# Output projection of four batches placed between the steps of the attention's drain, in a fused cross-attention kernel

## Chip, cores and metric
One core of one Trainium2 chip runs the kernel. The metric is the device time of one execution in microseconds (us); less is better. Engines are called PE (TensorE), DVE (VectorE), ACT (ScalarE), POOL (GpSimd) and SP (SyncE, which issues most DMAs).

## What is computed
A cross-attention layer with 20 heads of 32 over 32 batches of 256 queries (width 640) and 256 context rows (width 1024), of which the last 8 are "ip" keys with their own weights, mask and softmax. All in float32:

```
q, k, v       = x @ w_q, ctx[:, :-8] @ w_k, ctx[:, :-8] @ w_v
k_ip, v_ip    = ctx[:, -8:] @ w_k_ip, ctx[:, -8:] @ w_v_ip
attn          = softmax(q k^T / sqrt(32)) v + softmax(q k_ip^T / sqrt(32) + mask(boxes)) v_ip
out           = attn @ w_out + b_out + x
```

## The kernel before
Each float32 operand of a projection is split into a leading part (hi, rounded to the fast matmul type) and the rest (lo); `three_passes` (L749) multiplies hi*hi, hi*lo and lo*hi for every 128-row block and accumulates them in PSUM. A projection of one item is thus 15 matmuls (5 blocks) or 24 (8 blocks).

Every engine runs its own hand-written program; semaphores tie them together. `sweep` (L152) calls `period(b, ...)` once per batch and once more with b = 32 and cur false. A period has ten steps s. In step s PE first computes the scores of the unit that lies `SCORES_LAG` = 4 steps back (a unit is one chunk of four heads for 128 queries), then pieces of projections from the table `WORK`, the transposed scores of a chunk (lag 7, two halves), the transposed shifts (lag 6) and the values (lag 8). DVE takes the maximum of a unit's scores (L681), ACT the exponentials (L516, four calls with a running sum) and the logarithm of the sums, POOL the shifts (L426 to L435), which PE transposes (L837) and DVE copies into `stacked` (L699); the exponentials of the transposed scores (L562) times v give the attention (L821), which ACT copies (L551) and SP stores to `attn_dram`. There is one PSUM buffer for scores and one for transposed scores; the projections use `acc`, a ring of three banks, which ACT and DVE read (L500, L656, L659) and DVE frees (`acc_free`).

POOL splits the next batch's x and ctx (`split_x`, `split_ctx`, L379 to L389) in steps 3 to 9 of each batch but the last (`SPLITS`). SP loads both in step 0.

The period with b = 32 is the drain: four units of scores, the rest of three chunks and the values of four are left, spread over its steps 0 to 6, and no projection. In the last batch SP has loaded w_out (L342). In the drain's steps 0 to 4 ACT and DVE split one of its rows each into the memory of w_q (L539, L719); in step 5 SP loads the attention of batch 0 from `attn_dram` (L351) and its residual (L354), and ACT and DVE split the attention (`attn_leading` L568, `attn_rest` L726).

Then a second sweep runs the output stage, `out_period` per batch: four groups (two blocks of 128 queries, two halves of 320 columns) of 15 matmuls into four PSUM areas made of `scores` and `scoresT`; SP loads attention and residual ahead (L366, L370), POOL adds the bias to the residual (L445), DVE adds PSUM and residual (L742), ACT issues the store (L577).

Each engine works its instructions in program order, so a wait holds back all that stands behind it.

Of the kernel before, what the change touches and what calls it, by code (L numbers as in the profile page):

```python
# [30 lines left out]
P = 128  # L31
# [12 lines left out]
def decoupled_cross_attention(nc, x, boxes, w_q, w_k, w_v, w_k_ip, w_v_ip, w_out, b_out, x_cols, ctx_cols, ip_cols,  # L44
                              grid, ident, key_rows, out):
    B, S, D = x.shape
# [115 lines left out]

    def first(b):
        return isinstance(b, int) and b == 0
# [7 lines left out]
    with ExitStack() as held:  # L172
# [10 lines left out]
        wq_hi, wq_lo = sb("wq_hi", [P, DB, D], F32R), sb("wq_lo", [P, DB, D], F32R)  # L183
        wk_hi, wk_lo = sb("wk_hi", [P, CB, D], F32R), sb("wk_lo", [P, CB, D], F32R)
        wv_hi, wv_lo = sb("wv_hi", [P, CB, D], F32R), sb("wv_lo", [P, CB, D], F32R)
# [14 lines left out]
        with nc.sbuf_tensor("spare", [P, SPARE], F32) as spare:  # L200
# [16 lines left out]
        wo_hi, wo_lo = wq_hi, wq_lo  # L217
        wo_stage = ([ctx_in[:, 1, :, :].rearrange("p n s -> p (n s)")[:, n * D:(n + 1) * D] for n in range(3)]
                    + [x_in[:, 0, :, :].rearrange("p n s -> p (n s)")[:, n * D:(n + 1) * D] for n in range(2)])
        attn_in = [ctx_in[:, n, 0:DB, :].rearrange("p c q -> p (c q)") for n in range(2)]  # L220
        attn_hi = [xT_hi[:, n, :, :].rearrange("p c q -> p (c q)") for n in range(2)]
        attn_lo = [xT_lo[:, n, :, :].rearrange("p c q -> p (c q)") for n in range(2)]
        residual = [spare[:, n * QB * D:(n + 1) * QB * D].rearrange("p (t d) -> p t d", t=QB) for n in range(2)]
        out_sb = [spare[:, n * QB * D:(n + 1) * QB * D].rearrange("p (t d) -> p t d", t=QB) for n in range(2, 4)]
# [7 lines left out]
        out_acc = ([scores[:, 2 * n:2 * n + 2, :].rearrange("p h k -> p (h k)")[:, 0:HALF] for n in range(2)]  # L232
                   + [scoresT[:, 2 * n:2 * n + 2, :].rearrange("p h k -> p (h k)")[:, 0:HALF] for n in range(2)])
# [47 lines left out]
        wo_in, wo_hi_done, wo_split = sem("wo_in"), sem("wo_hi_done"), sem("wo_split")  # L281
        attn_loaded = [sem(f"attn_loaded{i}") for i in range(2)]
        res_loaded = [sem(f"res_loaded{i}") for i in range(2)]
        attn_hi_done, attn_split, res_ready = sem("attn_hi_done"), sem("attn_split"), sem("res_ready")
# [3 lines left out]
        def in_blocks(t):  # L288
            return t.rearrange("(t p) d -> p t d", p=P)

        with nc.Block() as block:
            @block.sync
            def _(sp):
# [19 lines left out]
                def period(b, turn, prev, cur):  # L313
                    for s in range(STEPS):
# [23 lines left out]
                        if last(b) and s == 1:  # L338

                            sp.wait_ge(acc_full, item_number(b, ORDER[0]))  # L340
                            for n in range(DB):
                                sp.dma_start(wo_stage[n], w_out[n * P:(n + 1) * P, :]).then_inc(wo_in, 16)  # L342

                        if last(b) and s == 9:
                            sp.wait_ge(kip_copied, CHUNKS * B)
                            sp.dma_start(bias_sb[:, :], b_out.unsqueeze(0).to_broadcast([P, D])).then_inc(bias_in, 16)
                        if not cur and s == 5:
# [400 lines left out]
            def _(pe):  # L748
# [142 lines left out]
                def out_period(b, odd, prev, cur):  # L891
                    if not cur:
                        return
# [73 lines left out]
```

## Time and profile before

| | us |
|---|---|
| median of 3 runs (2104.03 to 2105.18) | 2104.75 |
| the profiled run | 2103.77 |
| its span in the trace | 2102.0 |
| PE busy in it | 2049.1 |
| ACT / DVE / POOL busy | 1238.7 / 1178.3 / 682.3 |
| HBM traffic | 135 GB/s mean over the DMA engines |

The profile is one execution. Its page has the busy share of each engine in 40 slices of 52.5 us, with the clock granted to PE in tenths of full speed; the trace answers with tables of stretches, the chain of waits that ended last, instructions in order of time, and groups of instructions by line. "Idle before" is the time in which an engine had nothing to do ahead of an instruction, with what released it. A busy PE is not PE at its peak, since matmuls overlap; the starts of matmuls one after the other give their rate.

### The profile page before, as it was taken

How to read it: one execution, taken by the hardware profiler on the slowest of the kernel's cores; microseconds unless marked ns; L12 is line 12 of the kernel's file. 1: busy time of each engine (PE TensorE's matmuls, PEld its weight loads, DVE VectorE, ACT ScalarE, POOL GpSimd, SP SyncE). 2: the span in 40 equal slices, each digit the busy share in tenths (PEclk: the TensorE clock that was granted, in tenths of full speed). 3: DMA queues.
4: the chain of work that ended last, by engine and by line, in shares of the span. 5: the costliest groups of instructions: out<-in, count | busy, mean ns of one | idle time of the engine just before them, and what ended most of it. 6: DMA issues, size and time to landing. Idle time of an engine off the chain costs nothing.

```text
span 2102.0 us, 52021 instructions
## 1 busy us (share of the span) xinstructions
PE 2049.1 (97%) x16888; PEld 1905.2 (91%) x16888; DVE 1178.3 (56%) x2629; ACT 1238.7 (59%) x4084; POOL 682.3 (32%) x1448
## 2 busy tenths in 40 slices
PE   6899999999999999999999999999999999799999
PEld 6799999989999989999989999989999998699999
DVE  7655555555555555555555565555555665333333
ACT  6366666666666666666666666666666666311110
POOL 4333333333333333333333333333333331233332
PEclk9899999999999999999999999999999999699999
DMA  8567777767777777777767777767777777466665
GB/s 271 120 119 119 120 122 122 122 117 119 120 120 118 122 124 122 120 120 119 120 115 121 122 122 119 120 108 119 116 115 115 115 119 118 140 222 223 221 224 188
DMA packets 172246, 284.72 MB, mean 135 GB/s; under 512 B 13968, under 2 KB 116496, under 8 KB 167728
## 3 DMA queue, kind: packets, MB, share of 16 engines
q1 hardware_dynamic: 163248, 260.23, 66.7%
q10 hardware_dynamic: 8704, 20.97, 2.5%
q8 instruction: 135, 2.21, 0.5%
q14 instruction: 159, 1.30, 0.3%
HBM read 112.72 MB, written 42.60 MB: 74 GB/s over the span
## 4 chain that ended last, share of the span: by engine, by line
PE 94%; DVE 3%; ACT 1%; issue 1%; DMA 1%; SPq 0%; POOL 0%; DVEq 0%; ACTq 0%
PE acc L756 57%; PE pv L821 8%; PE scores L852 7%; PE scoresT L867 7%; PE scores L756 7%; PE scoresT L756 7%; PE scoresT L837 2%; DVE wk_lo L611 1%; ACT scores L516 1%; DVE neg_max L681 0%; DVE wv_lo L611 0%; DMA stacked<-qk 0%; DMA spare<-in_L_xattn_w_k_ip_dram 0%; DVE wq_lo L611 0%; DMA ctx_in<-attn_dram 0%
## 5 line engine op out<-in xcount | busy, mean ns | idle before, releaser
L516 ACT ACTIVATE scores<-scores,neg_max 128x248 f32<-128x248 f32 x1280 | 563.1, 440 | 332.8 <-DVE neg_max L681 332.2
L562 ACT ACTIVATE probsT<-scoresT 128x1024 f32<-128x1024 f32 x320 | 331.1, 1035 | 189.9 <-PE scoresT L867 189.8
L426 POOL TENSOR_TENSOR shift<-neg_max,logs 128x8 f32<-128x8 f32 x320 | 64.9, 203 | 1123.9 <-ACT logs L529 1016.5
L756 PE MATMUL acc<-cT_hi,wk_hi 128*128 128x248 f32 (+1 forms) x1320 | 373.6, 283 | 16.0 <-DVE wk_lo L611 14.2
L681 DVE TENSOR_REDUCE neg_max<-scores 128x4 f32<-128x992 f32 x320 | 377.3, 1179 | 0.0
L756 PE MATMUL acc<-cT_lo,wk_hi 128*128 128x248 f32 (+1 forms) x1320 | 368.0, 279 | 0.0
L756 PE MATMUL acc<-cT_hi,wk_lo 128*128 128x248 f32 (+1 forms) x1320 | 367.8, 279 | 0.0
L756 PE MATMUL acc<-wv_hi,cT_hi 128*128 128x320 f32 x1056 | 334.3, 317 | 2.3 <-DVE v L631 2.2
L756 PE MATMUL acc<-wv_hi,cT_lo 128*128 128x320 f32 x1056 | 326.9, 310 | 0.0
L756 PE MATMUL acc<-wv_lo,cT_hi 128*128 128x320 f32 x1056 | 326.9, 310 | 0.0
L756 PEld LDWEIGHTS acc<-cT_hi,wk_hi 128*128 128x128 f32 x1320 | 251.7, 191 | 31.1 <-issue 25.3
L516 ACT ACTIVATION_READ_ACCUMULATOR scores<-scores,neg_max 128x1 f32 x1280 | 260.3, 203 | 0.0
L756 PEld LDWEIGHTS acc<-cT_lo,wk_hi 128*128 128x128 f32 x1320 | 252.1, 191 | 0.0
L756 PEld LDWEIGHTS acc<-cT_hi,wk_lo 128*128 128x128 f32 x1320 | 251.6, 191 | 0.0
L703 DVE TENSOR_REDUCE sums<-ip_shifted 128x4 f32<-128x32 f32 x320 | 59.6, 186 | 341.8 <-ACT ip_shifted L521 340.4
L756 PE MATMUL acc<-xT_hi,wq_hi 128*128 128x256 f32 x800 | 233.5, 292 | 4.2 <-DVE v L631 4.2
L756 PE MATMUL acc<-xT_hi,wq_lo 128*128 128x256 f32 x800 | 227.2, 284 | 0.0
L756 PE MATMUL acc<-xT_lo,wq_hi 128*128 128x256 f32 x800 | 227.2, 284 | 0.0
L756 PEld LDWEIGHTS acc<-wv_hi,cT_hi 128*128 128x128 f32 x1056 | 199.1, 189 | 28.8 <-issue 25.9
L852 PE MATMUL scores<-stacked 96*128 96x256 f32 x1280 | 207.9, 285 | 15.3 <-issue 7.0
L867 PE MATMUL scoresT<-stacked 128*128 128x256 f32 x1280 | 207.6, 285 | 3.3 <-ACT probsT L562 3.3
L699 DVE CAST stacked<-scoresT 32x1024 fp32r<-32x1024 f32 x160 | 194.8, 1217 | 21.5 <-PE scoresT L837 16.0
(73 smaller groups left out, 4205.6 us busy)
## 6 DMA issues: line engine op xcount, KB each, us to landing
stacked<-qk SPq DMA_DIRECT2D x480, 256.0 KB, 6.3
ctx_in<-in_ctx_cols_dram SPq DMA_DIRECT2D x32, 1024.0 KB, 6.0
x_in<-in_x_cols_dram SPq DMA_DIRECT2D x32, 640.0 KB, 8.4
attn_dram<-attnT SPq DMA_DIRECT2D x160, 128.0 KB, 4.3
ctx_in<-attn_dram SPq DMA_DIRECT2D x32, 640.0 KB, 6.9
spare<-in_x_dram SPq DMA_DIRECT2D x32, 640.0 KB, 5.3
out_dram<-spare ACTq DMA_DIRECT2D x32, 640.0 KB, 6.9
spare<-in_L_xattn_w_k_ip_dram SPq DMA_DIRECT2D x8, 320.0 KB, 7.5
```

What stands on the lines that cost most here:

```text
L426: nc.gpsimd.tensor_tensor(shift[:, r, :, :], neg_max[:, r, :, :], logs[:, r, :, :], ALU.subtract).then_inc(shift_step, 1)
L516: ins = nc.scalar.activation(scores[:, h, 0:TEXT], scores[:, h, 0:TEXT], ACT.Exp, bias=neg_max[:, r, 0, h:h + 1], accum_out=sums[:, r, 0, ...
L562: nc.scalar.activation(probsT[:, t, :, :], scoresT[:, :, :], ACT.Exp).then_inc(probsT_done, 1)
L611: nc.vector.tensor_tensor(split_row(n, 1), stage(n), split_row(n, 0).bitcast(F32), ALU.subtract) \
L681: nc.vector.tensor_reduce(neg_max[:, r, 0, :], scores[:, :, 0:TEXT], AX.X, ALU.max, negate=True).then_inc(max_done, 1)
L699: nc.vector.tensor_copy(stacked[ROWS:P, stack_slot(ct, c), :, 0, :], shiftsT.unsqueeze(1).to_broadcast([DH, HC, S])).then_inc(shifts_in, 1)
L703: nc.vector.tensor_reduce(sums[:, r, 1, :], ip_shifted[:, r, :, :], AX.X, ALU.add) \
L756: mm = nc.tensor.matmul(to, stationary(s_part, n), moving(m_part, n), start=(n == 0 and s_part == 0 and m_part == 0), stop=(n == blocks - ...
L821: mm = nc.tensor.matmul(pv[DH * h:DH * (h + 1), 0:S], v[:, t, col:col + DH], probsT[:, t, h, :], start=(t == 0), stop=(t == QB - 1))
L837: mm = nc.tensor.transpose(shiftsT[:, t * P:(t + 1) * P], shifts[:, t, :].bitcast(F32), ident_sb[:, :])
L852: mm = nc.tensor.matmul(scores[:, h, :], stacked[0:ROWS, slot, h, 0, (u % 2) * P:(u % 2 + 1) * P], stacked[0:ROWS, slot, h, 1, :], start=T ...
L867: mm = nc.tensor.matmul(scoresT[:, h, :], stacked[:, slot, h, 1, t * P:(t + 1) * P], stacked[:, slot, h, 0, :], start=True, stop=True)
```

## The change
The output projection of batches 0 to 3 (`DRAINED` = 4) is issued inside the drain: in each of its steps 0 to 7 PE computes two groups (`project_out`), one ahead of and one behind the attention's own pieces. DVE's eviction (`with_residual`) of the first stands at the end of the step, of the second at the start of the next one, ahead of the maximum. The groups go to the three banks of `acc`, no longer to `scores` and `scoresT`; `groups_since` gives how many groups back a bank was last used. The output stage proper has the 28 batches from 4 on.

w_out is loaded in step 0 of the last batch, into the memory where the next batch's x and ctx would lie, and POOL splits it there in steps 3 to 9. Attention and residuals of the first batches are loaded from step 4 of the last batch on; batches 0 and 1 use memory of the query and key weights that the last batch has finished with (`early`), the others the memory of w_v (`late`). ACT and DVE split the attention of batch 0 in the last batch's step 6, of batches 1 to 4 in the drain's steps 0, 2, 4 and 6. POOL adds the bias in the drain's steps 0, 1, 3, 5 and 7. SP issues the stores in place of ACT, behind the next residual's load; the last batch is stored in two halves. x (as residual) and out are laid out in DRAM by the host as [batch, partition, 1280]. The sizes and values computed are the same. The core of the diff:

```diff
+        wo_in_rows, wo_hi, wo_lo = wo_rows(x_in, ctx_in), wo_rows(xT_hi, cT_hi), wo_rows(xT_lo, cT_lo)
+
+        early = [[t[:, 0:CHUNKS, n * S:(n + 1) * S] for n in range(2)] for t in (wq_hi, attn_raw, wk_lo)]
+        late = [[wv_lo[:, :, :].rearrange("p n d -> p (n d)")[:, n * DB * S:(n + 1) * DB * S].rearrange(
+            "p (c q) -> p c q", c=CHUNKS) for n in pair] for pair in ((0, 1), (2, 3))]
+        late = [late[0], [late_rows[:, n, :].rearrange("p (c q) -> p c q", c=CHUNKS) for n in range(2)], late[1]]
...
-        out_acc = ([scores[:, 2 * n:2 * n + 2, :].rearrange("p h k -> p (h k)")[:, 0:HALF] for n in range(2)]
-                   + [scoresT[:, 2 * n:2 * n + 2, :].rearrange("p h k -> p (h k)")[:, 0:HALF] for n in range(2)])
+        OUT_BANKS = [g % RING for g in range(8)]
+
+        def out_acc(g):
+
+            return acc[:, OUT_BANKS[g], 0:HALF]
+
...
+    def out_sweep(engine, period):
+
+        period(DRAINED, DRAINED % 2)
+        with engine.Fori(0, (B - 4 - DRAINED) // 2) as i:
+            for n in range(DRAINED + 1, DRAINED + 3):
+                period(2 * i + n, n % 2)
+        for b in range(B - 3, B):
+            period(b, b % 2)
+
...
+    def drained(s):
+
+        return s // 2, s // 2 % 2, 2 * (s % 2)
...
+                        if s == 0 and last(b):
+                            sp.wait_ge(acc_full, item_number(b, ORDER[0]))
+                            for n in range(DB):
+                                sp.dma_start(wo_in_rows[n], w_out[n * P:(n + 1) * P, :]).then_inc(wo_in, 16)
                         if s == 7 and cur and not first(b):
                             sp.wait_ge(pv_done, CHUNKS * b)
                             sp.dma_start(v[TAIL:P, 1, :], v_ip_dram[bass.ds(b * IP, IP), :]).then_inc(v_ip_loaded, 16)
+                        if last(b) and s == 4:
+                            sp.wait_ge(acc_full, item_number(b, ("q", 1)) + 1)
+                            load_attention(0, 0)
+                        if last(b) and s == 8:
+                            sp.wait_ge(acc_full, item_number(b, ("q", 3)) + 1)
+                            load_attention(1, 1)
+                            sp.wait_ge(kip_copied, chunk_number(b, 2))
+                            sp.dma_start(bias_sb[:, :], b_out.unsqueeze(0).to_broadcast([P, D])).then_inc(bias_in, 16)
+                        if last(b) and s == 9:
+                            sp.wait_ge(acc_full, item_number(b, ("q", CHUNKS - 1)) + 1)
+                            load_residual(0, 0)
...
+                        if not cur and s == 0:
                             sp.wait_ge(acc_full, item_number(B, ORDER[0]))
-                            sp.dma_start(attn_in[0], attn_dram[0].rearrange("p c q -> p (c q)")) \
-                                .then_inc(attn_loaded[0], 16)
-                            sp.wait_ge(scoresT_done, QB * CHUNKS * B)
-                            sp.dma_start(residual[0], in_blocks(x[0])).then_inc(res_loaded[0], 16)
+                            load_residual(1, 1)
+                            load_attention(2, 0)
+                        if not cur and s == 1:
+                            load_residual(2, 0)
+                            load_attention(3, 1)
+                        if not cur and s in (2, 4, 6):
+                            if s != 4:
+                                load_residual(3 if s == 2 else 4, 1 if s == 2 else 0)
+                            store(s // 2 - 1, (s // 2 - 1) % 2)
+                            if s != 2:
+                                load_attention(s // 2 + 2, s // 2 % 2)
+
+                def load_attention(b, odd):
+
+                    if isinstance(b, int) and b < DRAINED + 2:
+                        for c in (CHUNKS - 2, CHUNKS - 1):
+                            sp.wait_ge(attn_saved[c % 2], saved_count(b, c))
+                    if started(b - 3):
+                        sp.wait_ge(attn_split, b - 1)
+                    sp.dma_start(attn(RAW, b, odd), attn_dram[b]).then_inc(
+                        attn_early[odd] if is_early(b) else attn_loaded[odd], 16)
+
+                def load_residual(b, odd):
+
+                    if started(b - 3):
+                        sp.wait_ge(out_ready, 4 * (b - 1))
+                    sp.dma_start(residual(b, odd), in_groups(x[b])).then_inc(
+                        res_early[odd] if is_early(b) else res_loaded[odd], 16)
+
+                def store(b, odd):
+
+                    sp.wait_ge(out_ready, 4 * (b + 1))
+                    sp.dma_start(in_groups(out[b]), out_sb[odd]).then_inc(out_saved[odd], 16)
...
-                def out_period(b, odd, prev, cur):
-                    if cur and not first(b):
-                        if started(b - 1):
-                            sp.wait_ge(attn_split, b - 1)
-                        sp.dma_start(attn_in[odd], attn_dram[b].rearrange("p c q -> p (c q)")) \
-                            .then_inc(attn_loaded[odd], 16)
-                        if started(b - 1):
-                            sp.wait_ge(out_ready, 4 * (b - 1))
-                        sp.dma_start(residual[odd], in_blocks(x[b])).then_inc(res_loaded[odd], 16)
-
-                sweep(sp, out_period, apart=3, turns=2)
+                def out_period(b, odd):
+                    if not last(b):
+                        load_residual(b + 1, 1 - odd)
+                    store(b - 1, 1 - odd)
+                    if not (isinstance(b, int) and b + 2 >= B):
+                        load_attention(b + 2, odd)
+
+                out_sweep(sp, out_period)
+                odd = (B - 1) % 2
+                for t in range(QB):
+                    sp.wait_ge(out_ready, 4 * (B - 1) + 2 * (t + 1))
+                    sp.dma_start(in_groups(out[B - 1])[:, 2 * t:2 * t + 2, :], out_sb[odd][:, 2 * t:2 * t + 2, :]) \
+                        .then_inc(out_saved[odd], 16)
+                sp.wait_ge(out_saved[1 - odd], 16 * (B // 2))
+                sp.wait_ge(out_saved[odd], 16 * (B // 2 + 1))
...
-                        for kind, n in SPLITS[s] if cur and not last(b) else []:
+                        for kind, n in SPLITS[s] if cur else []:
...
+                        if not cur and s == 0:
+                            pool.wait_ge(bias_in, 16)
+                        if not cur and s in (0, 1, 3, 5, 7):
+                            with_bias((s + 1) // 2, (s + 1) // 2 % 2)
+
+                def with_bias(b, odd):
+
+                    if is_early(b):
+                        pool.wait_ge(res_early[odd], 16)
+                    else:
+                        pool.wait_ge(res_loaded[odd], 8 * (b - odd))
+                    as_rows = residual(b, odd).rearrange("p (t f) d -> p t f d", f=2)
+                    nc.gpsimd.tensor_tensor(as_rows, as_rows, bias_sb.rearrange("p (f d) -> p f d", f=2).unsqueeze(1)
+                                            .to_broadcast([P, QB, 2, HALF]), ALU.add) \
+                        .then_inc(res_ready, 1)
...
+                        if not cur and s in (2, 4, 6):
+                            attn_leading(s // 2 + 1, (s // 2 + 1) % 2)
...
-                        if not cur and s < DB:
-                            if s == 0:
-                                act.wait_ge(wo_in, 16 * DB)
-                                act.wait_ge(acc_full, item_number(B - 1, ("q", 4)) + 1)
-                            nc.scalar.activation(wo_hi[:, s, :], wo_stage[s], ACT.Copy).then_inc(wo_hi_done, 1)
-                        if not cur and s == 5:
+                        if last(b) and s == 6:
                             attn_leading(0, 0)
+                        if not cur and s == 0:
+                            attn_leading(1, 1)
 
...
+                    if started(b - 3):
                         act.wait_ge(out_full, 4 * (b - 1))
-                    nc.scalar.activation(attn_hi[odd], attn_in[odd], ACT.Copy).then_inc(attn_hi_done, 1)
+                    nc.scalar.activation(attn(HI, b, odd), attn(RAW, b, odd), ACT.Copy).then_inc(attn_hi_done, 1)
 
...
-                def out_period(b, odd, prev, cur):
-                    if cur and not first(b):
-                        attn_leading(b, odd)
-                    if prev:
-                        act.wait_ge(out_ready, 4 * b)
-                        act.dma_start(in_blocks(out[b - 1]), out_sb[1 - odd]).then_inc(out_saved[1 - odd], 16)
-
-                sweep(act, out_period, apart=3, turns=2)
-                for slot in range(2):
-                    act.wait_ge(out_saved[slot], 16 * (B // 2))
+                def out_period(b, odd):
+                    if not last(b):
+                        attn_leading(b + 1, 1 - odd)
+
+                out_sweep(act, out_period)
...
+                        if not cur and 1 <= s <= 2 * DRAINED:
+                            ob, odd, n = drained(s - 1)
+                            with_residual(ob, odd, (n + 1,))
...
+                        if not cur and s in (2, 4, 6):
+                            attn_rest(s // 2 + 1, (s // 2 + 1) % 2)
...
-                        if not cur and s < DB:
-                            dve.wait_ge(wo_hi_done, s + 1)
-                            nc.vector.tensor_tensor(wo_lo[:, s, :], wo_stage[s], wo_hi[:, s, :].bitcast(F32),
-                                                    ALU.subtract).then_inc(wo_split, 1)
-                        if not cur and s == 5:
+                        if last(b) and s == 6:
                             attn_rest(0, 0)
+                        if not cur and s == 0:
+                            attn_rest(1, 1)
+                        if not cur and s < 2 * DRAINED:
+                            ob, odd, n = drained(s)
+                            with_residual(ob, odd, (n,))
+
+                def with_residual(b, odd, groups):
+
+                    if groups[0] == 0:
+                        dve.wait_ge(res_ready, b + 1)
+                        if started(b - odd - 1):
+                            dve.wait_ge(out_saved[odd], 8 * (b - odd))
+                    for n in groups:
+                        dve.wait_ge(out_full, 4 * b + n + 1)
+                        nc.vector.tensor_tensor(out_sb[odd][:, n, :], out_acc(4 * odd + n), residual(b, odd)[:, n, :],
+                                                ALU.add) \
+                            .then_inc(out_ready, 1)
...
+                def project_out(b, odd, n):
+
+                    g, t, half = 4 * odd + n, n // 2, n % 2
+                    if first(b) and n == 0:
+                        pe.wait_ge(x_lo_done, len(X_PARTS) * (B + 1))
+                        pe.wait_ge(c_lo_done, len(C_PARTS) * (B + 2))
+                        pe.wait_ge(acc_free, item_number(B, ORDER[0]))
+                    if n == 0:
+                        pe.wait_ge(attn_split, b + 1)
+                    if started(4 * b + n - groups_since(g) + 1):
+                        pe.wait_ge(out_ready, 4 * b + n - groups_since(g) + 1)
+                    three_passes(
+                        out_acc(g),
+                        lambda part, c: attn((HI, LO)[part], b, odd)[:, c, t * P:(t + 1) * P],
+                        lambda part, c: (wo_hi, wo_lo)[part][c][:, half * HALF:(half + 1) * HALF], DB, out_full)
+
...
+                        if not cur and s < 2 * DRAINED:
+                            project_out(*drained(s))
...
+                        if not cur and s < 2 * DRAINED:
+                            ob, odd, n = drained(s)
+                            project_out(ob, odd, n + 1)
...
-                pe.wait_ge(wo_split, DB)
-                pe.wait_ge(exp_done, UNITS * B)
```

## Rows read from the trace of the kernel before

**Rows 1.** The page, 40 slices of the span: PE's busy tenths.

```profile
PE   6899999999999999999999999999999999799999
```

**Rows 2.** Stretches: length, busy us (PE, PEld, DVE, ACT, POOL), granted clock, DMA share, GB/s.

```profile
1760.00:1780.00 20.00, 20.00 (x176) 18.31 (x175) 10.72 (x27) 13.71 (x49) 1.70 (x9) 1.00 0.69 94
1780.00:1800.00 20.00, 12.08 (x69) 7.81 (x67) 11.88 (x26) 13.45 (x45) 2.25 (x12) 0.61 0.43 69
1800.00:1820.00 20.00, 12.78 (x69) 9.20 (x70) 4.67 (x6) 8.47 (x15) 3.47 (x4) 0.54 0.45 153
...
1900.00:2000.00 100.00, 100.00 (x684) 100.00 (x683) 37.22 (x57) 14.00 (x11) 34.52 (x12) 1.00 0.67 229
```

**Rows 3.** The chain of waits: start us, length us, what.

```profile
1766.81 0.48 PE scoresT L867 x4
...
1769.12 0.48 PE scores L852 x4
...
1771.57 1.00 PE pv L821 x16
...
1782.23 1.91 ACT scores L516 x8
...
1814.00 6.65 PE scores L756 x30
1820.65 4.40 PE scoresT L756 x30
...
2097.89 0.49 DVE spare L742
```

**Rows 4.** PE in order of time, drain: start, us, line, idle before.

```profile
1779.90 0.64 PE L852 MATMUL scores<-stacked 96*128 96x256 f32 x4
1780.81 0.39 PE L837 MATMUL scoresT<-ident_sb,shifts 128*32 128x128 f32 x2 [0.26 <-POOL shifts L435]
...
1784.19 1.11 PE L852 MATMUL scores<-stacked 96*128 96x256 f32 x4 [2.00 <-ACT scores L516]
...
1789.76 1.19 PE L852 MATMUL scores<-stacked 96*128 96x256 f32 x4 [1.27 <-ACT scores L516]
```

**Rows 5.** DVE in order of time, start of the drain.

```profile
1780.51 0.42 DVE L659 TENSOR_TENSOR qk<-acc,qk 128x248 fp32r<-128x248 f32 x1 [1.03 <-ACT qk L500]
...
1781.02 1.18 DVE L681 TENSOR_REDUCE neg_max<-scores 128x4 f32<-128x992 f32 x1
...
1782.55 1.22 DVE L699 CAST stacked<-scoresT 32x1024 fp32r<-32x1024 f32 x1
```

**Rows 6.** POOL in order of time, end of the batch before the last.

```profile
1721.63 1.29 POOL L389 TENSOR_TENSOR cT_lo<-ctx_in,cT_hi 128x512 fp32r<-128x512 f32 x1
```

**Rows 7.** DVE in order of time, step 7 of the last batch.

```profile
1764.38 1.18 DVE L681 TENSOR_REDUCE neg_max<-scores 128x4 f32<-128x992 f32 x1
```

**Rows 8.** Groups by line, 1828 to 2095: count, busy us, mean ns, idle before.

```profile
L445 POOL TENSOR_TENSOR spare<-spare,kip 128x1280 f32<-128x1280 f32 x30 | 89.1, 2970 | 176.0 <-DMA spare<-in_x_dram 176.0
...
L726 DVE TENSOR_TENSOR xT_lo<-ctx_in,xT_hi 128x1280 fp32r<-128x1280 f32 x30 | 44.8, 1492 | 64.5 <-ACT xT_hi L568 64.5
L568 ACT ACTIVATE xT_hi<-ctx_in 128x1280 fp32r<-128x1280 f32 x29 | 36.9, 1273 | 218.5 <-DVE spare L742 210.6 <-issue 7.8
L742 DVE TENSOR_TENSOR spare<-scoresT,spare 128x320 f32<-128x320 f32 x60 | 29.4, 490 | 100.1 <-PE scoresT L756 100.1
```

**Rows 9.** DVE and POOL in order of time, a batch of the output stage.

```profile
1860.29 0.49 DVE L742 TENSOR_TENSOR spare<-scoresT,spare 128x320 f32<-128x320 f32 x1 [1.71 <-PE scoresT L756]
...
1866.29 2.98 POOL L445 TENSOR_TENSOR spare<-spare,kip 128x1280 f32<-128x1280 f32 x1 [5.96 <-DMA spare<-in_x_dram]
```

**Rows 10.** The page, DMA issues: queue, count, KB each, us from issue to landing.

```profile
spare<-in_x_dram SPq DMA_DIRECT2D x32, 640.0 KB, 5.3
out_dram<-spare ACTq DMA_DIRECT2D x32, 640.0 KB, 6.9
```

**Rows 11.** DMA busy tenths in 40 slices of 2096 to 2102.

```profile
DMA  0000000000000000000000899999998994000000
```

More of the change, by code:

```diff
@@ L223, in decoupled_cross_attention, with wo_rows @@
-        residual = [spare[:, n * QB * D:(n + 1) * QB * D].rearrange("p (t d) -> p t d", t=QB) for n in range(2)]
-        out_sb = [spare[:, n * QB * D:(n + 1) * QB * D].rearrange("p (t d) -> p t d", t=QB) for n in range(2, 4)]
+        X_NEXT, C_NEXT = B % 2, (B + 1) % 2
+        def wo_rows(x_part, c_part):
+            return ([x_part[:, X_NEXT, :, :].rearrange("p n s -> p (n s)")[:, n * D:(n + 1) * D] for n in range(XR)]
+                    + [c_part[:, C_NEXT, :, :].rearrange("p n s -> p (n s)")[:, n * D:(n + 1) * D]
+                       for n in range(DB - XR)])
@@ new lines, in is_early, with attn, residual @@
+        def is_early(b):
+            return isinstance(b, int) and b < 2
+        def attn(part, b, odd):
+            return (early if is_early(b) else late)[part][odd]
+        HI, RAW, LO = range(3)
+        flat = [t.rearrange("p n s -> p (n s)")[:, 0:QB * D] for t in (x_in[:, 1 - X_NEXT, :, :],
+                                                                       ctx_in[:, 1 - C_NEXT, :, :])]
+        out_sb = [t.rearrange("p (g d) -> p g d", d=HALF) for t in flat]
+        def residual(b, odd):
+            if is_early(b):
+                return out_sb[odd]
+            return late_rows[:, 2 + odd, :].rearrange("p (g d) -> p g d", d=HALF)
@@ L231, in decoupled_cross_attention, with groups_since @@
         shiftsT = scoresT[0:DH, 0, :]
-        out_acc = ([scores[:, 2 * n:2 * n + 2, :].rearrange("p h k -> p (h k)")[:, 0:HALF] for n in range(2)]
-                   + [scoresT[:, 2 * n:2 * n + 2, :].rearrange("p h k -> p (h k)")[:, 0:HALF] for n in range(2)])
+        OUT_BANKS = [g % RING for g in range(8)]
+        def out_acc(g):
+            return acc[:, OUT_BANKS[g], 0:HALF]
+        def groups_since(g):
+            before = [n for n in range(g) if OUT_BANKS[n] == OUT_BANKS[g]]
+            return g - before[-1] if before else g + 8 - max(n for n in range(8) if OUT_BANKS[n] == OUT_BANKS[g])
         W_ROWS = [(w, hi, lo, r) for w, hi, lo, n in (
@@ L337, in period @@
                                              ).then_inc(stack_in[slot], 16)
[L338 to L346, printed above, removed]
@@ L421, in period @@
                             pool.wait_ge(ctx_loaded, 16 * (b + 3))
+                        if s == 2 and last(b):
+                            pool.wait_ge(wo_in, 16 * DB)
                         if got:
@@ L724, in attn_rest @@
                 def attn_rest(b, odd):
                     dve.wait_ge(attn_hi_done, b + 1)
[L726 removed]
+                    nc.vector.tensor_tensor(attn(LO, b, odd), attn(RAW, b, odd), attn(HI, b, odd).bitcast(F32),
+                                            ALU.subtract) \
                         .then_inc(attn_split, 1)
                 sweep(dve, period, apart=1, turns=TURNS)
[L731 to L743 removed]
@@ L745, in _, with out_period @@
-                sweep(dve, out_period, apart=3, turns=2)
+                def out_period(b, odd):
+                    if not last(b):
+                        attn_rest(b + 1, 1 - odd)
+                    with_residual(b, odd, range(4))
+                out_sweep(dve, out_period)
             @block.tensor
@@ L929, in _key_rows, with _rows @@
     return out
+def _rows(a):
+    import numpy as np
+    n, rows, cols = a.shape
+    return np.ascontiguousarray(a.reshape(n, rows // P, P, cols).transpose(0, 2, 1, 3).reshape(n, P, -1))
 def _columns(a):
```

95 lines of the change are left out of this document (41 added, 54 removed).

## The prediction, made before the changed kernel had run

> **What bounds the kernel now.** I read the page's slices first [rows 1]: TensorE (PE) is busy everywhere after the setup except in one slice late in the run. Then the table by stretches [rows 2]: PE fills 1760 to 1780, is busy 12.1 and 12.8 of 20 us in the two stretches from 1780 to 1820 at a granted clock of 0.61 and 0.54, and from 1900 to 2000 is busy without a gap. So there are three stages: 32 batches of projections and attention, a drain in which the last batch's attention is finished, and the output projection. The chain of waits [rows 3] prices the last: its first pair of accumulation groups begins at 1814.00 and takes 6.65 us, each later pair 4.40, and PE's last group ends at 2097.89. That is 128 groups (32 batches, two row blocks, two halves) of 2.20 us. In the drain PE issues the first scores at 1779.90 [rows 4] and then waits between short pieces; no output group is there. The kernel is bound by PE before and after the drain, and by the chain DVE maximum, ACT exponentials, PE scores inside it. What is worth something here is PE time in the drain.
>
> **The move of 16 groups.** Four batches are 16 groups: 16 x 2.20 = 35.2 us of PE work [rows 3] goes between the drain's steps. The output stage keeps 112 groups, 246.4 us. What counts is how long the drain now is. I lay PE's own queue from 1779.90. Per-piece times at full clock: scores and transposed scores 0.48 each, values 1.00 [rows 3], a transposition pair of the shifts 0.39 [rows 4] (its successor starts after about 0.31).
> - Four units of scores (4 x 0.48 = 1.9), three chunks of transposed scores in two halves (6 x 0.48 = 2.9), three transpositions (3 x 0.31 = 0.9), four chunks of values (4 x 1.00 = 4.0): 9.7 us.
> - The groups: 35.2 us. Restarts of a projection behind the values, about 0.1 each by my estimate: 0.4.
> - Together 45.3 us if nothing makes PE wait.
>
> **The waits that are left in the drain.** I follow DVE, ACT and POOL in their program order.
> - Group 0 of batch 0 waits for all three accumulator banks to be free, the last by DVE's low part of the last key projection, which starts at 1780.51 and takes 0.42 [rows 5]. PE is done with its scores at 1780.38, so it stands until about 1781.0: 0.6 us. POOL's split of w_out's last part isn't later: in the batch before, that split (1.29) began at 1721.63 [rows 6], and the corresponding scores came some 4 us after its end.
> - Step 0: PE runs group 0 to 1783.2, the transposition, the values to 1784.6, group 1 to 1786.8. DVE has the maximum (1.18) and, after the transposition, the 1.22 copy into stacked [rows 5], to 1784.8. ACT ends its exponentials where it did (1.91 from 1782.23) [rows 3], and does the leading part of batch 1 (1.27) to 1786.9; DVE subtracts (1.49) to 1788.4 [rows 8]. POOL adds the bias to residual 0 (2.97) between about 1786.1 and 1789.1, behind its shifts of that step. DVE stands before the first eviction until then, evicts twice (0.49 each) [rows 8] to 1790.1, and only then takes the maximum of the next unit, to 1791.3. ACT's exponentials end at 1793.3. PE, which has meanwhile done scores, transposed scores and groups 2 and 3, wants the scores bank at 1792.7: it stands 0.7 us.
> - Step 2 to 3: ACT's leading part of batch 2 fills ACT's wait for the maximum; DVE's rest of batch 2 (1.49) goes ahead of the 1.22 copy, which ends some 0.7 us before PE wants it. The exponentials end at 1798.2, PE wants the bank at 1799.6. No wait. An eviction of batches 2 to 4 also waits for the store two batches back, issued by SP behind the store of a chunk of attention in steps 2, 4 and 6; by my walk they land (6.9) [rows 10] 1 us or more ahead of the first eviction, and PE wants the bank 4 us later still. Steps 4 to 7 have no unit left, and all that PE needs is there 1 us or more early. The banks are a ring of three, so a group waits for one two to five back; the eviction takes 0.49 and the next group lasts 2.20.
> So waits of 1.3 us, between 0 (both covered) and about 8: the four DVE/ACT steps each as long as before (5.5 between 1784.19 and the next scores, [rows 4]) with the added 1.49 and two evictions in front, about 7.5 against 5.9 on PE (4.40 of groups and some 1.5 of its own pieces), is 4 x 1.6 = 6.4 more. I take 1.3, as the walk through the queues gives it. The drain's PE work then ends at 1779.90 + 45.3 + 1.3 = 1826.5.
>
> **Inside the last batch.** w_out is loaded one step earlier in place of the next batch's x and ctx, and POOL splits it as it splits those in each batch; ACT and DVE lose five copies and five subtractions in the drain, hidden now by PE. POOL's splits are covered by PE at full speed in every other batch. Added in step 6: 1.27 on ACT and 1.49 on DVE [rows 8]. DVE's maximum that began at 1764.38 [rows 7] starts near 1766.0, so the exponentials move by 1.5 us, to just where PE wants the bank at 1769.1 [rows 3]: 0.2 us, bounds 0 and 1.5. SP's queue gets four waits before the loads, all for projections already finished, and three transfers of 640 KB and the bias; queued behind them are the copies into stacked of the same batch, wanted at least 3 us after they would land.
>
> **Output stage.** Per batch the same four groups, 1.27 on ACT, 1.49 and 4 x 0.49 on DVE, 2.97 on POOL, all beside 8.80 of PE. Residual: in the trace DVE's last eviction of a batch is at 1860.29 and POOL's bias add on the load that this released runs from 1866.29 to 1869.27 [rows 9], 9.0 us later; the first eviction that needs it comes 8.8 + 2.2 = 11.0 after, and PE needs that bank again only at 15.4. The change keeps this distance. x and out now lie in DRAM with each partition's two rows side by side, the same bytes in fewer pieces, beside 8.80 of PE as well. The stores go from ACT's queue to SP's, behind the residual's load. Cost 0, with that cover; I price its loss below.
> **End.** Behind PE's last group come 0.49 and a store. In the last 6 us of the trace its packets fill 11 of 40 slices, 1.65 us for 640 KB [rows 11]; the change leaves 320 KB for the very last store: 0.8 us less, bounds 0 and 1.
>
> **Sum.** PE's end: 1826.5 + 246.4 + 0.2 = 2073.1 against 2097.89, so 24.8 less, and 0.8 at the end: 25.6. The profiled run took 2103.77 with a span of 2102.0; it would become 2078.2 with a span of 2076.4. Against the median of 2104.75 that is 2079.2.
>
> **Rivals.**
> - The drain's chain sets the pace (DVE in program order: it stands for POOL's bias add, then evicts, then takes the maximum). For it: my margins in steps 1 to 3 are below 1 us, and one late residual moves everything behind it one for one. Against: after step 3 there's no unit. Price: the 6.4 us above less the 0.7 counted, 5.7: 2084.9, between 2082 and 2088.
> - No wait at all: 1.5 less, 2077.7; with the larger saving at the end 2077.
> - The clock. PE's granted clock fell in the drain after idle stretches of 1 to 2 us, and the first pair of output groups took 6.65 where 4.40 is usual [rows 3, 4]: 2.25 for one return. If the two short waits are enough, 4.5: 2083.7. Against: full clock up to 1780 in spite of small gaps [rows 2]. The Trainium skill (TensorE: Matmul & The Clock Gate, section HAM oscillation) has idle gaps of PE lower its clock and busy stretches restore it; by that rule filling the drain removes the loss, and what it leaves is a question of the two gaps, 4.5 us by the row.
> - Slower: the output stage becomes bound by the residual. Place: SP's queue, which now carries the stores as well. A load lands 5.3 us after issue, a store 6.9 [rows 10]. The bias add ends 9.0 after the release and may end at about 14.9, so a landing may grow by 5.9, to 11.2. Above that every us costs 28 us, and with 0.9 us per batch the gain is gone: it decides at 12.1. If each load stands behind a whole store, 5.3 + 6.9 = 12.2: 28 x 1.0 = 28 us, 2107; at 13.0 us it is 50, 2130. Against: the DMA engines are 0.67 busy in that stage at the same bytes [rows 2], so a queue empties in each batch, and the load is issued first. The Trainium skill (DMA: Bandwidth & Descriptors, section Queues, rings and completion order) says that each DMA engine alternates between the rings of the two issuing engines and takes one ring in order, so that a load behind a store on one ring does lose its turns; no row of this trace has both on one queue.
> - The change doesn't do what it says: the groups don't fill the gaps but come on top, because every piece waits for the one before across engines. Drain 34 + 35 us: no change, 2104.
>
> **Chances.** Forecast 0.62, chain in the drain 0.18, no wait 0.06, clock 0.05, residual-bound 0.05 (slower), no change 0.04. The range leaves out the last two, and the far ends: 2076.5 to 2088. About 0.2% (4 us) is what a measurement of this kernel can tell from none: faster 0.91, within it 0.04, slower 0.05.
>
> **What would show it.** Right: PE 20 of 20 us busy at full clock from 1781 on, except for two gaps below 1 us; the last group near 2073; output groups on acc every 2.20 us. Wrong: gaps ahead of scores in each step of the drain, with ACT or DVE as releaser (rival one); PE's wait for out_ready repeating in every batch behind POOL's bias add (the slower one); low granted clock after 1781. The forecast fails most likely by DVE's order in the drain.

## The result, and the profile after

The changed kernel takes 2083.76 us (median of 4 runs, 2082.45 to 2087.23), the kernel before 2104.39 beside it: ratio 0.9901, 95% interval 0.9889 to 0.9913. It is 20.6 us faster; 25.6 were forecast (2079.2 against a median of 2104.75). The time lies in the stated range, but 4.6 from the forecast: it is nearest to two of the rivals, the chain in the drain (2084.9) and the clock (2083.7).

The page: the slice in which PE was not full [rows 1] is gone.

```profile
span 2082.7 us, 51860 instructions
...
PE   6899999999999999999999999999999999999999
...
PEclk9999999999999999999999999999999999999999
```

The table of stretches [rows 2], same columns:

```profile
1760.00:1780.00 20.00, 18.58 (x160) 16.66 (x160) 14.27 (x30) 12.24 (x41) 8.69 (x18) 1.00 0.64 84
1780.00:1800.00 20.00, 16.72 (x129) 15.26 (x128) 9.15 (x22) 11.18 (x36) 4.32 (x9) 1.00 0.98 270
1800.00:1820.00 20.00, 19.59 (x151) 17.43 (x151) 15.34 (x19) 10.07 (x27) 11.40 (x11) 1.00 0.43 131
...
1900.00:2000.00 100.00, 100.00 (x684) 100.00 (x683) 37.54 (x56) 14.02 (x11) 35.27 (x12) 1.00 0.68 226
```

The granted clock is 1.00, full speed, in all of them, where it was 0.61 and 0.54 in the drain. But PE is idle for 3.3 us between 1780 and 1800, and for 1.4 between 1760 and 1780, a stretch that had been full. PE in order of time shows each wait, and the 16 groups on `acc`:

```profile
1764.67 0.64 PE L975 MATMUL scores<-stacked 96*128 96x256 f32 x4
...
1771.61 0.71 PE L975 MATMUL scores<-stacked 96*128 96x256 f32 x4 [1.42 <-ACT scores L634]
...
1783.91 0.38 PE L879 MATMUL acc<-xT_hi,wq_hi 128*128 128x320 f32 x1 [0.64 <-DVE qk L772]
...
1795.06 0.41 PE L879 MATMUL acc<-xT_hi,wq_hi 128*128 128x320 f32 x1 [1.48 <-DVE x_in L851]
...
1798.68 0.72 PE L975 MATMUL scores<-stacked 96*128 96x256 f32 x4 [1.16 <-ACT scores L634]
...
1806.03 0.73 PE L990 MATMUL scoresT<-stacked 128*128 128x256 f32 x4 [0.34 <-DVE stacked L817]
```

From starts to starts these five cost 1.6, 0.8, 1.6, 1.3 and 0.5 us. For the first, the same two scores before the change:

```profile
1763.59 0.64 PE L852 MATMUL scores<-stacked 96*128 96x256 f32 x4
...
1768.95 0.64 PE L852 MATMUL scores<-stacked 96*128 96x256 f32 x4
```

DVE and POOL of the changed kernel in the same stretch say why:

```profile
1765.80 2.53 DVE L857 TENSOR_TENSOR wk_lo<-attn_raw,wq_hi 128x1280 fp32r<-128x1280 f32 x1 [1.31 <-ACT wq_hi L686]
...
1789.74 1.49 DVE L857 TENSOR_TENSOR wk_lo<-attn_raw,wq_hi 128x1280 fp32r<-128x1280 f32 x1 [1.71 <-ACT wq_hi L686]
1794.52 0.89 DVE L851 TENSOR_TENSOR x_in<-acc,x_in 128x320 f32<-128x320 f32 x2 [3.29 <-POOL x_in L555]
...
1795.42 1.18 DVE L797 TENSOR_REDUCE neg_max<-scores 128x4 f32<-128x992 f32 x1
...
1800.99 2.33 DVE L803 TENSOR_TENSOR ip_shifted<-ip_scores,neg_max 128x32 f32<-128x32 f32 x1
```

```profile
1765.68 1.29 POOL L492 TENSOR_TENSOR cT_lo<-ctx_in,cT_hi 128x512 fp32r<-128x512 f32 x1
...
1791.55 2.94 POOL L555 TENSOR_TENSOR x_in<-x_in,kip 128x1280 f32<-128x1280 f32 x1 [2.56 <-DMA x_in<-in_x_dram]
...
1800.35 2.93 POOL L555 TENSOR_TENSOR ctx_in<-ctx_in,kip 128x1280 f32<-128x1280 f32 x1
```

Two things stand out. POOL waited 2.56 us for the residual of batch 0, which landed 11.8 us after its issue (the page's issue row, below), and DVE waited 3.29 us for POOL with the next maximum behind it. And two of DVE's subtractions were stretched: one of 1.49 took 2.53, one of 0.19 took 2.33, each with a POOL instruction running beside it. The chain of waits has the landing of that residual as its longest wait:

```profile
1779.60 11.81 DMA x_in<-in_x_dram
```

The output stage is as it was: 2.20 us a group, the residual landing 5.1 us after issue, the stores now on SP's queue at 6.0 to 6.2 [rows 10].

```profile
late<-in_x_dram SPq DMA_DIRECT2D x30, 640.0 KB, 5.1
out_dram<-x_in SPq DMA_DIRECT2D x16, 640.0 KB, 6.2
out_dram<-ctx_in SPq DMA_DIRECT2D x15, 640.0 KB, 6.0
...
x_in<-in_x_dram SPq DMA_DIRECT2D x1, 640.0 KB, 11.8
```

**The measure used below.** Across the profiled runs, the scores of step 7 of the last batch begin anywhere from 1762.96 to 1767.55, with nearly all the same work ahead of them, so a difference of 1 us is hard to read from medians. So each run is also read in its trace from those scores to the start of DVE's last eviction, called **the late part**: before 2097.89 - 1763.59 = 334.30, changed 2079.57 - 1764.67 = 314.90. The change there is -19.4; the rest of its gain is the end of the run, 4.11 before and 3.13 after. The late part is read from one execution of each variant.

### The profile page after: what moved, and what is told of

Same layout as the page of the kernel before. It is cut to its first block, busy times and chain, and to the rows that moved or that the text cites. A ratio compares the mean times of both kernels' runs of the same rounds, so it can differ in the third digit from the quotient of the medians.

```text
span 2082.7 us, 51860 instructions
## 1 busy us (share of the span) xinstructions
PE 2040.6 (98%) x16888; PEld 1899.3 (91%) x16888; DVE 1182.9 (57%) x2624; ACT 1233.0 (59%) x4079; POOL 694.4 (33%) x1462
## 4 chain that ended last, share of the span: by engine, by line
PE 92%; DVE 3%; issue 1%; DMA 1%; ACT 1%; SPq 0%; POOL 0%; DVEq 0%; ACTq 0%; POOLq 0%
PE acc L879 69%; PE pv L944 7%; PE scores L975 7%; PE scoresT L990 7%; PE scoresT L960 2%; DVE wk_lo L724 1%; ACT scores L634 1%; DMA x_in<-in_x_dram 1%; DVE neg_max L797 1%; DVE wv_lo L724 0%; DMA stacked<-qk 0%; DMA spare<-in_L_xattn_w_k_ip_dram 0%; DVE wq_lo L724 0%; POOL x_in L555 0%; DVE mask L710 0%
## 5 line engine op out<-in xcount | busy, mean ns | idle before, releaser
L879 PE MATMUL acc<-cT_hi,wk_lo 128*128 128x248 f32 (+2 forms) x1344 | 374.8, 279 | 0.0
L879 PE MATMUL acc<-xT_hi,wq_hi 128*128 128x256 f32 (+1 forms) x816 | 239.7, 294 | 6.3 <-DVE v L744 4.1
L879 PE MATMUL acc<-xT_lo,wq_hi 128*128 128x256 f32 (+1 forms) x816 | 232.9, 285 | 0.0
```

The lines of the kernel that those rows point to most:

```text
L879: mm = nc.tensor.matmul(to, stationary(s_part, n), moving(m_part, n), start=(n == 0 and s_part == 0 and m_part == 0), stop=(n == blocks - ...
```

## The experiments

**The changed kernel once more.**

> The changed kernel once more, beside the three variants of this group. All theories expect its own time, 2083.8 us within 0.1%, and the same waits of PE in its trace: 1.4 us ahead of the scores of the last batch's step 8, and in the drain 0.6 ahead of group 0, 1.5 ahead of the second group of step 1, 1.2 ahead of the scores of step 2.

Median 2082.94, ratio 0.9889 (0.9871 to 0.9907). Late part 2082.32 - 1767.55 = 314.77, with the same five waits (1.42, 0.64, 1.34, 1.16, 0.35). The late part repeats within 0.15 us where the medians differ by 0.8. It is not always so close: act_stores, below, shows one thing in it that changes from execution to execution.

**Is it the filling of the drain, or w_out's early split?**

```diff
-                        if not cur and s < 2 * DRAINED:
-                            project_out(*drained(s))
...
+                        if not cur and s == 9:
+                            for ob in range(DRAINED):
+                                for n in range(4):
+                                    project_out(ob, ob % 2, n)
```

> As changed, but the 16 groups of batches 0 to 3 are issued behind the drain's last piece of attention instead of between its steps (with their evictions and later loads behind it too); the early split of w_out and the early loads stay. If filling PE's idle time is the gain: PE is again idle between the steps, its clock falls again, the drain with the 16 groups behind it is 13 to 16 us longer than in the changed kernel, 2097 to 2100. The rest, 4 to 7 us below the kernel before, is what w_out's split in the last batch and the early loads give. If the early split were the gain, 2084 to 2086.

2104.34 us, ratio 0.9997 (0.9987 to 1.0006); late part 2097.26 - 1763.20 = 334.06, that of the kernel before within 0.3. Its stretches:

```profile
1780.00:1800.00 20.00, 11.70 (x76) 7.69 (x74) 14.94 (x24) 12.00 (x40) 7.82 (x13) 0.66 0.90 257
1800.00:1820.00 20.00, 14.24 (x79) 10.12 (x79) 5.49 (x8) 9.08 (x18) 6.48 (x6) 0.58 0.17 54
```

PE idles and its clock falls as before the change. The other parts together, which I had expected to give 4 to 7 us, give nothing here. The wait of 1.42 ahead of the scores of step 8 is still there, and the chain holds a copy into `stacked` that took 9.57 us, where the page's median for these copies is 6.3 in the changed kernel; the scores of the second to last unit waited 3.66 us for it. It was issued behind the early loads, which is the likely reason, but not shown: no run takes them away.

```profile
1783.65 9.57 DMA stacked<-qk
...
1793.27 1.24 PE scores L981 x4
```

So with all else in place, the placing of the 16 groups is worth 19.2 us of the late part. Whether the early split would be worth something without the crowded queue wasn't tried.

**The late residual.**

```diff
-                        if last(b) and s == 8:
+                        if last(b) and s == 7:
                             sp.wait_ge(acc_full, item_number(b, ("q", 3)) + 1)
                             load_attention(1, 1)
```

> The load of batch 1's attention and of the bias is issued in step 7 of the last batch instead of step 8, so that the residual of batch 0 (step 9) has SP's queue nearly to itself. Theory of the late residual: it lands some 5 to 7 us after its issue instead of 11.8, POOL's bias add starts right behind its shifts, about 2.5 us earlier against PE's clock of events, PE's 1.5 us wait ahead of the second group of step 1 is gone and the one ahead of the scores of step 2 falls below 1 us: 2.0 to 2.6 us less than the changed kernel. Theory of DVE's order alone (the added evictions and subtractions make the drain's steps too long whenever the residual comes): the load lands early too, but PE's waits stay within 0.5 us of what they were, time within 0.5 us.

The residual lands in 5.4 us instead of 11.8, POOL adds the bias with no wait, and PE's wait ahead of the second group of step 1 is gone. The wait of 1.16 ahead of the scores of step 2 is unchanged. Late part 313.57, 1.3 less. The median is 2084.98, 2 above that of changed_again beside it: the profiled execution came late to its step 7 (1767.18), but where the other three lost their time no trace shows, so the gain stands in the late part alone. Each theory was half right: the late landing cost 1.3, and a wait of 1.16 stays even with the residual in time. Two things feed it. POOL begins the add only behind its own shifts, and the add now runs beside DVE's subtraction for batch 1, which takes 3.52 us instead of 1.49 and has the evictions and the maximum behind it:

```profile
1791.46 2.96 POOL L555 TENSOR_TENSOR x_in<-x_in,kip 128x1280 f32<-128x1280 f32 x1
```

```profile
1792.26 3.52 DVE L857 TENSOR_TENSOR wk_lo<-attn_raw,wq_hi 128x1280 fp32r<-128x1280 f32 x1 [1.71 <-ACT wq_hi L686]
```

**The stretched subtraction.** One edit moves DVE's subtraction away from POOL's work, one moves POOL's work away from it.

```diff
                         if not cur and s in (2, 4, 6):
                             attn_rest(s // 2 + 1, (s // 2 + 1) % 2)
+                        if last(b) and s == 9:
+                            attn_rest(0, 0)
...
-                        if last(b) and s == 6:
-                            attn_rest(0, 0)
```

> DVE's subtraction for batch 0 moves from the end of step 6 of the last batch to step 9, behind the unit's maximum, where DVE waits 1.8 us for the exponentials and POOL is idle. Theory that it stood for POOL's running split in step 6 (2.5 us for an instruction that takes 1.5): it takes 1.5 us at its new place, and PE's wait of 1.4 us ahead of the scores of step 8 is gone: 1.3 to 1.6 us less than the changed kernel. Theory that any added subtraction in the last batch costs its length: the wait moves to step 9 or to the drain's first scores, time within 0.5 us of the changed kernel.

It takes 1.48, PE's 1.42 ahead of step 8 is gone (median 2082.45). Late part 2079.19 - 1767.26 = 311.93, 3.0 less: more than expected, as the residual now also landed in 6.6 us and the wait behind it is gone too.

```diff
-                        for kind, n in SPLITS[s] if cur else []:
+                        for kind, n in ((SPLITS[s] if s not in (7, 8) else [] if s == 7 else SPLITS[7] + SPLITS[8])
+                                        if last(b) else SPLITS[s]) if cur else []:
```

> As changed, but in the last batch POOL splits w_out's part of step 7 one step later, with that of step 8, so that POOL is idle when DVE subtracts for batch 0 at the end of step 6. Theory that DVE stands for POOL's running instruction: the subtraction takes 1.5 us instead of 2.5 at the same place, and PE's wait ahead of the scores of step 8 falls from 1.4 to about 0.4 us; the wait in the drain behind the late residual stays or falls. Theory that the subtraction is slow by its addresses (it writes 1 KB pieces into the key weights): 2.5 us as before.

```profile
1766.87 1.49 DVE L858 TENSOR_TENSOR wk_lo<-attn_raw,wq_hi 128x1280 fp32r<-128x1280 f32 x1 [1.31 <-ACT wq_hi L687]
```

Same place, same addresses, 1.49 us, and PE's wait is 0.40. POOL's running instruction was the cause. The subtraction at its own length still costs something there: step 7 to step 8 takes 5.92 (1765.72 to 1771.64) against 5.36 before the change. Late part 2079.47 - 1765.72 = 313.75, median 2082.04.

**Both edits.**

> Both edits together. If the two waits have separate causes, the gains add: 3.3 to 4.2 us less than the changed kernel, near 2080. If one cause feeds both (a late last batch makes the residual late), less than 2.5 us.

Late part 2077.39 - 1765.45 = 311.94, no more than the second edit alone; median 2082.22. The gains don't add, because in rest_step9's execution the residual had already landed in time. That this came of the last batch being on time isn't shown: with the load of batch 1 in step 8 the residual took 6.6 us there, but 11.6 in split_step8 and 9.0 in act_stores. With that load in step 7 it took 4.3 to 5.4 in all six variants that have it, so that edit is the sure one.

**The stores' queue.**

```diff
+                    act.wait_ge(out_ready, 4 * b)
+                    act.dma_start(in_groups(out[b - 1]), out_sb[1 - odd]).then_inc(out_saved[1 - odd], 16)
```

> As changed, but in the output stage ACT issues the stores again (except the last batch's). Theory that the stores behind the residual's load on SP's queue cost nothing: 2.20 us per group in both, residual landing 5.1 to 5.3 us, time within 0.3 us of the changed kernel apart from noise. Theory of a shared queue that costs: PE's last group comes earlier.

2083.07 us; late part 2077.76 - 1764.15 = 313.61. Its output stage has the same 2.20 us per group and the residual lands in 5.4. The 1.3 us less aren't the stores': up to the drain's end its program is that of the changed kernel, but in this execution the residual of batch 0 landed after 9.0 us and PE didn't wait for it ahead of the second group of step 1. That wait is a matter of the execution.

**Bank and order, one by one, then together**, both on top of early_rest9.

```diff
-        OUT_BANKS = [g % RING for g in range(8)]
+        OUT_BANKS = [(g + 1) % RING for g in range(8)]
...
-                        pe.wait_ge(acc_free, item_number(B, ORDER[0]))
+                    if first(b) and n < RING:
+                        pe.wait_ge(acc_free, item_number(B, ORDER[0]) - RING + 1 + n)
```

> early_rest9 with one more edit: group 0 goes to the accumulator bank that is free first, each of the first three groups waits for its own bank alone. From the scores of the last batch's step 7 to PE's end early_rest9 took 311.9 us. Theory that the full-ring wait costs its 0.8 us once: PE's wait ahead of group 0 is gone; since DVE's maximum of step 1 hangs on the bias add and not on PE, the wait ahead of the scores of step 2 grows by what group 0 gains, and the total stays at 311.7 to 312.0. If the waits are independent: 311.1.

Late part 2076.90 - 1765.79 = 311.11, 0.8 less than early_rest9 (median 2082.74): the waits were independent and my own expectation missed. The wait ahead of step 2's scores stayed at 1.17 and didn't grow: POOL's add, behind PE's own pieces of step 0, moved up with them (it starts 21.8 us after the scores of step 7, where it was 22.6).

```diff
+                        if not cur and s == 0:
+                            pool.wait_ge(bias_in, 16)
+                            with_bias(0, 0)
...
+                        if not cur and s == 1:
+                            attn_rest(1, 1)
```

> early_rest9 with POOL's bias add of batch 0 ahead of its shifts in the drain's step 0, and DVE's subtraction of batch 1 behind the maximum in step 1. Theory that DVE in program order stands for the bias add and PE stands for DVE: the wait of 1.2 us ahead of the scores of step 2 goes, 310.4 to 310.8 against 311.9; the 0.8 us ahead of group 0 stays. Theory that the two edits of the bank and of the bias only work together: 311.5 or more here.

Late part 2073.26 - 1764.04 = 309.22, 2.7 less (median 2079.27), more than expected: the 1.16 went, and the late copy of step 3 (0.35) and some 0.3 in step 5 with it. The two edits also keep POOL's add (1781.76 to 1784.70) clear of DVE's subtraction (1789.73), which takes 1.49 again. How much of the gain is the earlier add and how much the subtraction's new place wasn't tried. One wait is left in its trace:

```profile
1781.64 0.39 PE L880 MATMUL acc<-xT_hi,wq_hi 128*128 128x320 f32 x1 [0.64 <-DVE qk L773]
```

> As changed, with the waits of its trace attacked in order: batch 1's attention and the bias loaded in step 7, batch 0's subtraction in step 9, the first group on the accumulator bank that is free first (with waits for that bank alone), POOL's bias add of batch 0 ahead of its shifts in the drain's step 0, batch 1's subtraction behind the maximum in step 1. From the scores of the last batch's step 7 to PE's end the changed kernel takes 314.9 us and the variant with both earlier edits 311.9. If the remaining waits (0.8 ahead of group 0, 1.2 ahead of the scores of step 2, 0.3 in step 3) come from the full-ring wait and from DVE standing for the bias add, it takes 309.8 to 310.4; if DVE's work in the drain's steps is too long in itself, 311 to 312.

```profile
1780.00:1800.00 20.00, 20.00 (x160) 18.31 (x159) 17.56 (x30) 12.29 (x38) 7.89 (x13) 1.00 0.73 189
1800.00:1820.00 20.00, 20.00 (x157) 18.38 (x156) 9.91 (x13) 8.33 (x18) 7.65 (x5) 1.00 0.42 141
```

PE is full. Late part 2071.56 - 1763.22 = 308.34, below the range that I gave. 2076.6 us, ratio 0.9865 (0.9848 to 0.9881).

> The tuned kernel once more, beside its two halves: 308.3 us from the scores of step 7 to PE's end, no wait of PE in the drain, 2076.6 us within 0.1%.

308.33 in the late part; median 2078.26, ratio 0.9877 (0.986 to 0.9894). This version beats both kernels: 6.6 us less than the changed one in the late part.

**The last store.**

```diff
-                for t in range(QB):
-                    sp.wait_ge(out_ready, 4 * (B - 1) + 2 * (t + 1))
...
+                store(B - 1, odd)
```

> As changed, but the last batch is stored by one transfer of 640 KB instead of two halves. Theory that the end is the last store's data: from DVE's last eviction to the end of the span 4.0 us instead of 3.1. Theory that a fixed cost sets it: 3.1 to 3.3.

From DVE's last eviction (2077.86) to the end of the span (2081.8) 3.9 us against 3.1 in the changed kernel: the last store's data counts, 0.8 us for 320 KB. Late part 314.90, as changed (median of 2 runs 2085.61).

## Why the prediction was right or wrong

- **The gain is PE time in the drain: right.** groups_behind takes it away and all of the late part's gain is gone.
- **The drain's PE work, 45.3 us without a wait: right.** The tuned kernel has no wait, and from 1779.54 to the end of batch 3's last group (2071.56 - 28 x 8.80 = 1825.16) takes 45.6, 0.3 more.
- **The waits left in the drain, 1.3 us: this step failed.** They are 4.2 from starts to starts (0.8, 1.6, 1.3, 0.5) and some 0.7 in smaller pieces (a slower start behind each wait, 0.2 for the copy of step 5); the drain took 50.6 (1782.62 to 1833.17) where I had 46.6. The mechanism of each was in the text: the full-ring wait (0.6 forecast, 0.8 measured), DVE standing for POOL's bias add with the maximum behind it (0.7 forecast, 1.3 measured). Not in the sum were the residual's landing, which I took as 5.3 from the output stage though it stands in SP's queue behind a load of batch 1's attention and the bias (11.8 and 11.7 in the two profiles of the changed kernel, 9.0 in act_stores, 4.3 to 5.4 with that load a step earlier), and DVE's 2.33 for a 0.19 us subtraction beside POOL's second bias add, which made the copy of step 3 late. The walk also let DVE subtract for batch 1 (1786.9 to 1788.4) beside POOL's add (1786.1 to 1789.1) at 1.49; where the two did meet, in early_loads, it took 3.52. The first rival named this mechanism, DVE standing for POOL's add with the maximum behind it, and priced it at 5.7. "One late residual moves everything behind it one for one" didn't hold: POOL waited 2.56 for it, and PE lost 1.6.
- **Inside the last batch, 0.2 us: this step failed.** Step 7 to step 8 takes 6.94 (1764.67 to 1771.61) against 5.36 before (1763.59 to 1768.95), 1.6 more. I took 1.49 for the subtraction from the output stage, where POOL is idle when it runs; in step 6 POOL was splitting w_out, and it took 2.53. Of the 1.6, 1.0 is this stretch and 0.6 the subtraction's own length (split_step8: 5.92). The stated bound was 1.5.
- **The output stage unchanged: right**, and the slower rival fell: 5.1 us to landing against the 11.2 that it would take. "No row of this trace has both on one queue" holds for the output's stores alone: SP's queue in the trace before has 128 KB stores to `attn_dram` among its loads. **The end, 0.8 less: right**, 1.0 measured, of which one_store shows 0.8. The DMA row behind it has 12 busy slices of 0.15 us, where the text counts 11.
- **The clock rival fell**, though its price, 2083.7, is the measured median: that is luck. Waits up to 1.5 us left the granted clock at 1.00, while in groups_behind, with PE waiting in each step, it fell to 0.66 and 0.58. **No change fell.**
- The sum: 1.4 more in the last batch, 3.9 more in the drain and 0.2 less at the end make 5.1 us; the medians have 25.6 - 20.6 = 5.0.

## What to carry to other kernels

When work is put into another stage's gaps, take each duration and each landing from a row with the same neighbours: which other engine is running, what stands ahead in the queue. In an engine that works in order, put the instructions for which the bounding engine waits (here the maximum) ahead of those that wait for someone else (an eviction that needs a bias add). And measure changes of 1 us between two fixed points of the trace, beside the medians, and more than once.

## What the hardware showed that I had not expected

In these traces a DVE subtraction of two SBUF operands stands still while POOL runs an instruction, and then takes its usual time. In the changed kernel one that starts at 1765.80 beside POOL's of 1765.68 to 1766.97 ends at 1768.33, 1.36 us after POOL; the one of 0.19 at 1800.99 ends at 1803.32, just behind POOL's 1803.28. It works both ways, in the drain's step 4:

```profile
1812.44 3.78 DVE L857 TENSOR_TENSOR wv_lo<-late,wv_lo 128x1280 fp32r<-128x1280 f32 x1 [0.27 <-ACT wv_lo L686]
1816.25 1.22 DVE L817 CAST stacked<-scoresT 32x1024 fp32r<-32x1024 f32 x1
1817.50 0.89 DVE L851 TENSOR_TENSOR x_in<-acc,late 128x320 f32<-128x320 f32 x2
```

```profile
1811.92 7.12 POOL L555 TENSOR_TENSOR late<-late,kip 128x1280 f32<-128x1280 f32 x2
```

The shortest, the median and the longest of POOL's adds on this tile, in ns:

```profile
L555 POOL TENSOR_TENSOR late<-late,kip x3: 2950/2963/4207, 1811.9 to 1832.8; 128x1280 f32<-128x1280 f32 x3
```

DVE stood until about 1814.9, where POOL's first add ends; POOL's second then took 4.2 instead of 2.95, while DVE subtracted. DVE's evictions at 1817.50, with one operand in PSUM, ran beside it at their usual 0.45 each. The Trainium skill (SBUF — State Buffer, section Who interferes with whom) states this: a DVE instruction with two SBUF inputs contends with a GpSimd instruction that reads SBUF, and the later one blocks until the first is through. The trace agrees, and split_step8 shows it by taking the POOL instruction away. Weighed before the run, that rule would have priced the subtraction of step 6 at up to 1.3 us more, POOL's 1.29 (an estimate); it took 1.04 more, of the 1.4 that were missing there.
